# Causal mask of an attention head: one 128-row product instead of two 64-row products

### Which function is being tuned?

```python
def _L2_attn_ref(x, w_in, w_out):
    ...
    scores = jnp.einsum('bhqd,bhkd->bhqk', q, k) * scale
    scores = scores + alibi_bias(H, L)[None]      # -inf where key > query
    attn = jax.nn.softmax(scores, axis=-1)
    ctx = jnp.einsum('bhqk,bhkd->bhqd', attn, v)
    ctx = ctx.transpose(0, 2, 1, 3).reshape(B, L, E)
    return jnp.einsum('ble,fe->blf', ctx, w_out)
```

### Which lines change?

For each head of a duo the mask is added by one product over all 128 rows, with the unrolled identity as weights and the unrolled table as the moving operand, in place of two products over 64 rows in the rows of that head. The values added are the same; a mask of a duo is 2 products instead of 4. The tables and everything else stay.

```diff
             def both_masked(buffer, at, which):
-
-                for other in range(2):
-                    for half in range(HALVES):
-                        rows = slice(HALF * half, HALF * (half + 1))
-                        last = pe.matmul(ps[:, 2 * buffer + half, at:at + P], ident16[rows, other, :], mask16[rows, which, other, :],
-                                         start=False, stop=other == 1)
+                for half in range(HALVES):
+                    last = pe.matmul(ps[:, 2 * buffer + half, at:at + P], ident16[:, 0, :], mask16[:, which, 0, :],
+                                     start=False, stop=True)
                 return last
```

### What did one profiled run look like?

How to read it: one execution, slowest core, us unless ns; L and a number is a source line. 1 busy time by engine, 2 the same in 40 slices (tenths; PEclk the granted TensorE clock), 3 DMA queues, 4 the chain that set the end, 5 groups by cost and what they waited for, 6 DMA issues and landing times.

```text
span 582.6 us, 9315 instructions; the slowest of 8 cores (572.8 to 582.6 us)
## 1 busy us (share of the span) xinstructions
PE 492.1 (84%) x3690; PEld 250.4 (43%) x3690; DVE 382.1 (66%) x779; ACT 244.7 (42%) x369; POOL 57.2 (10%) x100
## 2 busy tenths in 40 slices
PE   2938778789966889999997899999975779999986
PEld 2436455567353444333444644444443322333334
DVE  3898774754658788888420655556768588999503
ACT  3631332330221355676765222222323216888862
POOL 1021111110000100000000100000203000101100
PEclk9958799989976799999988899999978667999998
DMA  8500002904178500000002344000034735000000
GB/s 230 141 1 0 1 1 72 285 25 111 37 182 178 76 2 4 2 3 2 4 2 78 154 93 162 0 1 0 1 127 154 144 60 78 3 2 2 3 2 9
DMA packets 23921, 35.41 MB, mean 61 GB/s; under 512 B 2862, under 2 KB 16886, under 8 KB 23598
## 3 DMA queue, kind: packets, MB, share of 16 engines
q1 hardware_dynamic: 23590, 34.36, 23.6%
q10 hardware_dynamic: 288, 0.46, 0.3%
HBM read 27.39 MB, written 7.27 MB: 59 GB/s over the span
## 4 chain that ended last, share of the span: by engine, by line
PE 56%; DVE 20%; ACT 10%; DMA 6%; issue 4%; POOL 2%; SPq 2%; ACTq 0%; DVEq 0%
PE ps L705 10%; ACT work L1134 6%; PE ps L687 5%; PE ps L662 5%; DVE mcol L1338 5%; PE ps L981 5%; PE ps L962 5%; PE ps L983 5%; DMA ks<-kd 4%; PE ps L717 2%; DVE stats L1399 2%; PE ps L914 2%; PE ps L607 2%; DVE xn L1410 2%; PE ps L901 2%
## 5 line engine op out<-in xcount | busy, mean ns | idle before, releaser
L1338 DVE TENSOR_REDUCE mcol<-ps 128x2 f32<-128x1024 f32 (+3 forms) x160 | 164.7, 1062 | 35.8 <-PE ps L662 17.6
L1134 ACT ACTIVATE work<-ps 128x1024 f32<-128x1024 f32 (+3 forms) x160 | 141.5, 898 | 73.3 <-PE ps L646 37.0
L705 PE MATMUL ps<-work 128*32 128x256 f32 (+2 forms) x1216 | 92.2, 378 | 5.2 <-ACT xn L1116 4.5
L662 PE MATMUL ps<-ks,qs 48*128 48x512 bf16 (+4 forms) x320 | 62.0, 388 | 12.4 <-DVE mcol L1338 6.2
L687 PE MATMUL ps<-qs,ks 51*128 51x256 bf16 (+2 forms) x448 | 60.6, 315 | 3.8 <-DMA qs<-mpart 1.7
L1844 POOL TENSOR_TENSOR rstd<-var,mhalf 128x4 f32<-128x4 f32 (+1 forms) x21 | 21.7, 1031 | 240.1 <-DVE var L1405 196.6
L687 PEld LDWEIGHTS ps<-qs,ks 51*128 51x128 bf16 (+1 forms) x448 | 16.9, 95 | 63.0 <-issue 40.1
L1278 ACT ACTIVATE work<-ps 128x512 f32<-128x512 f32 x32 | 18.9, 597 | 58.4 <-PE ps L981 58.4
L607 PE MATMUL ps<-ident 128*128 128x128 f32 x310 | 41.9, 298 | 0.0
L607 PEld LDWEIGHTS ps<-ident 128*128 128x128 f32 x310 | 41.0, 215 | 1.8 <-issue 1.7
L1711 DVE TENSOR_TENSOR work<-work,ps 128x512 f32<-128x512 f32 x32 | 21.9, 686 | 29.8 <-PE ps L983 26.6
(11 more groups left out here) (262 smaller groups left out, 623.7 us busy)
## 6 DMA issues: line engine op xcount, KB each, us to landing
work<-gates SPq DMA_DIRECT2D x22, 256.0 KB, 7.8
work<-in_vpad SPq DMA_DIRECT2D x2, 2048.0 KB, 13.3
w<-in_w SPq DMA_DIRECT2D x1, 3072.0 KB, 21.9
kd<-work SPq DMA_DIRECT2D x6, 384.0 KB, 3.3
ks<-kd SPq DMA_DIRECT2D x12, 192.0 KB, 5.4
ks<-kd SPq DMA_DIRECT2D x6, 384.0 KB, 8.8
kd<-work SPq DMA_DIRECT2D x6, 256.0 KB, 3.3
work<-in_wmod SPq DMA_DIRECT2D x1, 1152.0 KB
```

Source lines behind the costliest of these rows:

```text
L662: last = pe.matmul(ps[:, 2 * a.buffer[use] + half, 0:keys], q_stack(a, qt // a.otiles)[rows, at, qt % a.otiles * P:(qt % a.otiles + 1) * P ...
L705: last = pe.matmul(ps[row:row + STRIP, AV_BANK, lo:hi], v[:, unit // a.maps, kt + j, sl], pslots[:, k % PSLOTS, sl % HALVES, j * a.qwidth ...
L1134: act.activation(pslots[:, k % PSLOTS, :, f:CH], ps[:, buffer:buffer + 2, f:CH], ACT.Exp).then_inc(s(n + "_exp"), 1)
L1338: dve.tensor_reduce(columns[:, i % 2, :, duo, qt % a.otiles, pc], ps[:, buffer:buffer + 2, 0:keys], AX.X, ALU.max).then_inc(s(n + "_mx"), 1)
```

### How long did it take before?

| | before |
|---|---|
| time, median of 2 runs | 585.72 us (584.81 to 586.62) |
| profiled execution | 584.44 us, span of its slowest core 582.6 us |
| spans of the 8 cores | 572.8 to 582.6 us |
| busy: TensorE / VectorE / ScalarE | 492.1 / 382.1 / 244.7 us |
| mask products (L646) | 512, 37.6 us busy, first 175.0 us, last 313.3 us |
| share of the mask's line in the chain from 175 to 314 us | 6.3% |

### What did the forecast say?

TensorE was taken to bound the causal attention; 208 changes of shape at 0.10 us make 21 us, of which 15 us reach the path, less a little for a rising clock: 599 us, range 589 to 608.

### What happened to the run time?

Run time went up by 4.9%.

The kernel with the change takes 613.86 us against 585.38 us; the ratio is 1.049, with a 95% interval of 1.045 to 1.053. It is slower by 28.5 us, outside the predicted range. Every time here is the median of all executions of a series, with the kernel before timed in the same series, while a ratio leaves out the executions in which a die ran visibly disturbed, so that the two don't divide out exactly.

What follows compares the result with a forecast made beforehand.

Steps and rivals of the forecast that it cites:

- the 13 us it forecast: Whole kernel: the predicted slowdown, 15 us of added TensorE time on the path less a little for the clock, giving 599 us.
- The streamed columns don't change: Masks in the causal attention: two whole-array products of 128 columns need the same two slots as today's four products.
- A change of shape costs 0.10 us, and some 208 are added: Causal attention: one change into each of 128 masks, one out of about 80 before scores; 208 x 0.10 = 21 us of TensorE.
- the two late loads that the prediction named: Profile before: L717 loads at 220.40 and L687 at 223.96, begun only with their product because the tile shape changes.
- 15 us of 21 come onto the path: Causal attention: of 21 us added to TensorE, 15 us lengthen the kernel, as 7 to 8 tenths of the chain is TensorE-bound.
- less a little for a clock that rises with the added gaps: Causal attention: a small unsized deduction from the 15 us, because TensorE's clock would rise with the added gaps.

### Why was the prediction wrong?

The prediction said 599 us, within 589 to 608, and gave slower by over 2% a chance of 0.59. The direction was right, and the mechanism it named is real. But the 13 us it forecast are half of the 28.5 us, because its sum had no term for a clock that falls, and the one remark it made on the clock had the wrong sign. Its 15 us for the pauses were themselves too many; that error hid a part of the other.

**The main cause.** The change puts a whole-array product between products of 64-row tiles. That adds 188 changes of tile shape to 194, and all but a few of them make TensorE pause 0.11 us. In the stretch where every step has masks, these pauses go with a TensorE clock that stays at its lower level, 1.2 GHz (granted clock 0.50), on most of the cores: it is there from 184 us on, as before, but comes back at 254 to 260 us. In the kernel before it came back from 190 us on, though on five of the eight cores it fell once more for some us before 228 us. Of the 28.5 us, about 25 are this clock: in the profile of the changed kernel the five cores with the stretch took 608.5 to 611.7 us, median 610.1, and the three without it 582.0 to 587.1 us, median 585.2, with the same instructions. The rest, some 4 us at the slowest core, goes with the pauses themselves: the three cores whose clock came back by 202 us were 10.4, 5.2 and 5.8 us longer than before. A one-column whole-array product behind each of the old masks reproduced the loss, 1.052 times the time before; the same column over a 64-row tile cost nothing, 0.995 times.

**"The streamed columns don't change" was right.** Two products over all rows take the two slots of four products over half the rows. Ahead of a product of whole-array shape a new mask takes 0.12 us.

**"A change of shape costs 0.10 us, and some 208 are added" was close.** It measured 0.11 us, and in the order of the code 188 are added (382 for 194). What the prediction left out is that a change goes away where a whole-array product follows the mask. With the turning of the maxima counted as such a product too, as its 0.12 us behind a mask show, some 180 pauses are added. This was to be seen in the profile before, where a mask took 0.11 us ahead of scores and 0.21 us ahead of a product of another shape, and where weights were loaded under the running product only if the shape stayed. Of the two late loads that the prediction named for this, the one at 220.40 us bears it; the row of the other, at 223.96 us, has it waiting 0.31 us for VectorE. The Trainium skill, TensorEngine Tiling (Array Packing), section Key Properties, says that a change of the tiling mode, as opposed to one between tiles of a mode, drains TensorE; the trace agrees in that it has a pause there, 0.11 us each way.

**"15 us of 21 come onto the path" was too much for the pauses alone.** On the cores at full clock 5 to 10 us of 180 x 0.11 = 20 us reached the end. The rest was taken up by waits that TensorE had anyway. Here is the chain of core 4 from 175 to 314 us before and, after it, with the change. The mask is L646 before and L643 with the change, the weighted sum L705 and L702, the scores L662 and L659, the pieces of maxima on TensorE L687 and L684, VectorE's maxima L1338 and L1335:

```profile
by line: PE ps L705 24.8%; PE ps L687 12.5%; DVE mcol L1338 12.3%; PE ps L662 8.4%; DMA ks<-kd 8.2%; ACT work L1134 7.9%; PE ps L646 6.4%; issue 6.0%; PE ps L717 5.9%; ACT xn L1116 2.5%; PE ps L672 1.3%; SPq L470 0.9%; PE ps L946 0.5%; SPq 
...
184.93 11.34 DMA ks<-kd
```

```profile
by line: PE ps L702 25.2%; PE ps L643 15.2%; PE ps L684 13.3%; PE ps L659 12.3%; DVE mcol L1335 9.4%; ACT work L1131 9.0%; issue 5.4%; PE ps L714 4.6%; ACT xn L1113 2.2%; DMA qs<-mpart 1.1%; PE ps L669 1.0%; POOL mpart L531 0.3%; POOL mrest
```

The load of the keys (8.2%, its 11.34 us from 184.93 us on are shown beneath) has left the chain, and VectorE's maxima fell from 12.3% to 9.4%; the mask rose from 6.4% to 15.2%. So TensorE's pauses first filled what it had waited for others, as far as this chain tells.

**The step that failed: "less a little for a clock that rises with the added gaps".** The prediction took a little off its 15 us for this and had no term for the opposite. On most cores the clock fell: on core 7, where 200 to 250 us had run at 0.97, it was 0.50 with the change, and so it was on four others. A rise is seen on core 4 alone, from 0.94 to 1.00 in the same stretch. Here is where the clock comes back on core 7 of the changed kernel: the masks alone out of TensorE's timeline, and the granted clock.

```profile
246.05 0.39 PE L643 MATMUL ps<-half 128*128 128x128 bf16 x2
249.43 0.39 PE L643 MATMUL ps<-half 128*128 128x128 bf16 x2
255.38 0.39 PE L643 MATMUL ps<-half 128*128 128x128 bf16 x2
258.50 0.28 PE L643 MATMUL ps<-half 128*128 128x128 bf16 x2
259.04 0.28 PE L643 MATMUL ps<-half 128*128 128x128 bf16 x2
260.15 0.28 PE L643 MATMUL ps<-half 128*128 128x128 bf16 x2
261.21 0.29 PE L643 MATMUL ps<-half 128*128 128x128 bf16 x2
```

```profile
254.00:256.00 2.00, 2.00 (x18) 0.50 0.00 0
256.00:258.00 2.00, 2.00 (x20) 0.63 0.00 0
258.00:260.00 2.00, 2.00 (x26) 1.00 0.00 0
```

It comes back only where the masks have thinned: this core has two of them between its masks at 241.60 and 255.38 us, and had nine in the 14 us ahead of that. All five cores came back between 254 and 260 us. But thinner masks are not all of it: the clock stayed at 0.50 through these 14 us, and once up it stood at 1.00 until 290 us although the masks came closely again (four from 258.50 to 261.21 us). With the old masks kept for the first 24 steps, up to about 230 us, and the new ones only behind, no core stayed at 0.50 and the time was 1.0074 times that before. The Trainium skill, TensorE: Matmul & The Clock Gate, section Part 1 (What's actually happening), says that the throttled state is the default and that activity releases it. The trace agrees for the rise: with 32 dense products put ahead of the first step, core 7 had 1.00 from 190 to 196 us, where the changed kernel without them had 0.50. A reader of the profile before could have had the warning: on every core the clock stood at 0.50 from 184 to 190 us and came back just behind that, in the middle of the dense masks.

**Raising the clock beforehand doesn't help.** With 32 dense products ahead of the first step, core 7 of the changed kernel reached 1.00 at 190 us and was at 0.50 from 196 to 258 us, and six others had lost the clock as well; the kernel took 623.8 us. With the old masks and the same dense products core 7 stayed at 1.00 and ended at 577.5 us. With the new masks of a step put together, 79 changes of shape fewer, the kernel took 1.033 times the time before in place of 1.049, although its cores at full clock were longer than those of the changed kernel.

**What stays open.** That the pauses are what the clock responds to, and not the change of shape in some other way, is inferred: no run made such pauses without a change of shape. Why three cores of eight got the clock back at 195 to 200 us and five did not is not shown either; they run the same instructions. Nor is it shown what in the work brought it back at 254 to 260 us.

### What carries over to other kernels?

A product with the same number of streamed columns isn't of the same price if its tile shape differs from its neighbours': count the changes of shape along TensorE's order and price each from a place in the profile where one occurs already (here 0.11 us). Then ask where TensorE's clock is at its lower level in the profile before, and whether the change thins the work there; a core can stay at half clock for 60 us, and on eight cores the slowest sets the time. If another shape is wanted, keep it away from the stretch in which the clock has to come back (1.007 times the time here with the last 68 of the 128 masks, 1.049 with all); putting the products of all 128 together gave back part (1.033).

### What was not expected of the hardware?

- Granted clock of 0.50 for over 60 us on cores whose TensorE counted as busy for 49.84 of 50 us. The busy share in the profile doesn't show the pauses, as the records of the products overlap them; the distances between starts do.
- Behind 32 dense products, from 190 to 196 us on core 7, TensorE was busy 4.43 of 6 us with the 64-row masks and kept a clock of 1.00; with the whole-array masks it was busy 5.15 of 6 us in the same stretch and lost the clock in the next. The busy share of the profile doesn't tell what the clock will do.
- A whole-array product of one single column among 64-row products costs 0.20 us of TensorE at full clock, and one behind each of 128 masks costs 30 us over the kernel, with the clock at 0.50 on all eight cores from 200 to 250 us.
